# Attention output divided with dimensions on partitions, and the context's operands of layer 1 made during layer 0

## What was changed

Heads of 32 and 64: out_sb is no longer turned. VectorE takes the reciprocal of the whole 128x256 half of sums and multiplies it with the 128x256 half of numerators, both in SBUF, straight into the operand of the output projection; `turn_y(4)` goes (three attentions, four calls). The context of layer 1 is loaded during layer 0's feed-forward, normalised before VectorE takes its first up product, and turned and projected (`context_operands32`, 18 items taken out by ScalarE) while VectorE quantises the hidden activations, in place of `keep_busy(12)`. Its keys stay in four parts of arena, its values in big_v and yT.

```diff
                 if i == 0:
-                    events += [("O", n - 1)] * (0 <= n - 1 < len(chunks)) + [("V", n)] * (0 <= n < len(chunks))
+                    events += [("V", n)] * (0 <= n < len(chunks)) + [("N", n - 1)] * (0 <= n - 1 < len(chunks))
...
-                return probs[:, n * BANK:(n + 1) * BANK] if n < 8 else arena[:, n * BANK + 6144:n * BANK + 6656]
+                return probs[:, n * BANK:(n + 1) * BANK] if n < 8 else arena[:, n * BANK + 2048:n * BANK + 2560]
...
                     def turn_shift(n):
                         pe.wait_ge(parts_ready.sem, parts_ready.at(n + 1))
-                        turn_bank_free(("T", n))
+                        if n:
+                            pe.wait_ge(shift_ready.sem, shift_ready.at(n))
...
-                    def turn_out(n):
-                        pe.wait_ge(out_copied.sem, out_copied.at(n + 1))
-                        turn_bank_free(("O", n))
-                        for t in range(2 if D == 8 else 4):
-                            last = nc.tensor.transpose(ps[:, 7, tokens(t)], out_sb[:, n % 2, tokens(t)], ident)
-                        last.then_inc(*out_turned.up())
...
                         elif kind == "E":
                             act.wait_ge(summed.sem, summed.at(n + 1))
                             if n >= 2:
-                                act.wait_ge(out_turned.sem, out_turned.at(n - 1))
-                            cols = slice(0, S if D == 8 else 2 * S)
-                            nc.scalar.copy(out_sb[:, n % 2, cols], ps[:, 6, cols]).then_inc(*out_copied.up())
+                                act.wait_ge(out_done.sem, out_done.at(n - 1))
+                            nc.scalar.copy(out_sb[:, n % 2, :], ps[:, 6, :]).then_inc(*out_copied.up())
...
-                        elif kind == "O":
+                        elif kind == "N":
                             b, g = chunks[n]
-                            dve.wait_ge(out_turned.sem, out_turned.at(n + 1))
-                            turned = ps[:, 7, 0:S].rearrange("p (t j s) -> p t j s", t=2, s=slot)
-                            r_ = rden[:, :, 0:R]
-                            if D == 8:
-                                sums = turned[:, :, :, 8]
-                            else:
-                                sums = ps[:, 7, S:2 * S].rearrange("p (t j x) -> p t j x", t=2, x=slot)[:, :, :, 0]
-                            chain(dve, dve_step, nc.vector.reciprocal(r_, sums))
-                            into = y[g * R * D // 512]
-                            at = g * R * D % 512
-                            dst = into[:, 2 * b:2 * b + 2, at:at + R * D].rearrange("p t (j d) -> p t j d", d=D)
-                            rb = r_.unsqueeze(3).broadcast_to([P, 2, R, D])
-                            nc.vector.tensor_tensor(dst, turned[:, :, :, 0:D], rb, MUL).then_inc(*out_done.up())
-
-
-        masked = arena[:, 4096:6144].rearrange("p (u a q) -> p u a q", u=8, a=2)
+                            out, sums = out_sb[:, n % 2, 0:S], out_sb[:, n % 2, S:2 * S]
+                            dve.wait_ge(out_copied.sem, out_copied.at(n + 1))
+                            chain(dve, dve_step, nc.vector.reciprocal(sums, sums))
+                            nc.vector.tensor_tensor(outT(g)[:, b * S:(b + 1) * S], out, sums, MUL).then_inc(*out_done.up())
+
+
+        masked = arena[:, 6144:8192].rearrange("p (u a q) -> p u a q", u=8, a=2)
...
+        ctx_rows = x2[:, :, :].rearrange("p t c -> p (t c)").rearrange("p (t c) -> p t c", t=8)
+        ctx_normed = x3[:, :, :].rearrange("p t c -> p (t c)").rearrange("p (t c) -> p t c", t=8)
+        ctxnT = y[:, 0:2, :].rearrange("p a t -> p (a t)")
+
+        def project(bank, W, g, src):
+
+            for j in range(4):
+                last = nc.tensor.matmul(bank[32 * j:32 * j + 32, :], W[:, 4 * g + j:512:NH], src, start=True,
+                                        stop=True, tile_position=(0, 32 * j))
+            return last
+
+        context_keys = [arena[:, 4096:5120], arena[:, 5120:6144], arena[:, 10240:11264], arena[:, 11264:12288]]
+        context_values = [big_v[:, 2048:4096], yT[:, 4:8, :].rearrange("p g t -> p (g t)")]
+
+        def context_operands32(w):
+
+            def turned(bank, h):
+                if h == 0:
+                    nc.tensor.wait_ge(loaded[0].sem, loaded[0].at(0))
+                for t in range(4):
+                    last = nc.tensor.transpose(bank[0:64, tokens(t)], ctx_normed[:, 4 * h + t, :], ident)
+                return last
+
+            def turned_taken(bank, h):
+                return nc.scalar.activation(ctxnT[0:64, h * BANK:(h + 1) * BANK], bank[0:64, :], ACT.Identity,
+                                            bias=w("a2_lny_b", 64), scale=w("a2_lny_g", 64))
+            items = [("act", lambda bank, h=h: turned(bank, h), lambda act, bank, h=h: turned_taken(bank, h))
+                     for h in range(2)]
+
+            def keys(bank, g, a):
+                if g == a == 0:
+                    nc.tensor.wait_ge(act_freed.sem, act_freed.at(2))
+                return project(bank, w("a2_wk"), g, ctxnT[:, a * BANK:(a + 1) * BANK])
+            for g in range(4):
+                for a in range(2):
+                    items.append(("act", lambda bank, g=g, a=a: keys(bank, g, a),
+                                  lambda act, bank, g=g, a=a: nc.scalar.copy(context_keys[g][:, a * BANK:(a + 1) * BANK], bank)))
+            for t in range(8):
+                items.append(("act", lambda bank, t=t: mm(bank, ctxnT[:, tokens(t)], w("a2_wv")),
+                              lambda act, bank, t=t: nc.scalar.copy(context_values[t // 4][:, t % 4 * 512:(t % 4 + 1) * 512], bank)))
+            return items
...
-        def turn_y(groups, group0=0, bias=None, y=y):
-
-            items = []
-            for g in range(groups):
-                def product(bank, g=g):
-                    for t in range(NT):
-                        last = nc.tensor.transpose(bank[:, tokens(t)], y[:, t, tokens(g)], ident)
-                    return last
-
-                def take(act, bank, g=g):
-                    if bias is None:
-                        return nc.scalar.copy(yT[:, group0 + g, :], bank)
-                    return nc.scalar.activation(yT[:, group0 + g, :], bank, ACT.Identity, bias=bias)
-                items.append(("act", product, take))
-            products(items)
+        def turn_y(bias):
+
+            def product(bank):
+                for t in range(NT):
+                    last = nc.tensor.transpose(bank[:, tokens(t)], y[:, t, 0:P], ident)
+                return last
+            products([("act", product, lambda act, bank: nc.scalar.activation(yT[:, 0, :], bank, ACT.Identity, bias=bias))])
...
-            layernorm(xn, x, sync=begin(1))
+            def start(sp):
+                begin(1)(sp)
+                sp.dma_start(ctx_rows[:, :, :], dram["ctx"]).then_inc(*ctx_loaded.up(16))
+            layernorm(xn, x, sync=start)
+
+            def normalise_context(dve):
+                dve.wait_ge(ctx_loaded.sem, ctx_loaded.at(0))
+                statistics(dve, ctx_rows, 8, 64)
+                normalise(dve, ctx_normed, ctx_rows, 8, 64)
...
-            products(items)
+            products(items, vector_first=normalise_context, scalar_first=root_of_variance,
+                     meanwhile=lambda pool: nc.gpsimd.memset(ctxnT[64:P, :], 0.0))
             hq = arena[:, 6144:8192]
-            with together() as block:
-                @block.vector
-                def _(dve):
-                    quantise(dve, hq, [hid], w("s_in_down"), sg)
-
-                @block.tensor
-                def _(pe):
-                    pe.wait_ge(dve_step.sem, dve_step.at(dve_step.now - 2))
-                    keep_busy(12)
+            products(context_operands32(weights("L1x")),
+                     vector_first=lambda dve: quantise(dve, hq, [hid], w("s_in_down"), sg))
...
+                def outT(g):
+                    return y[:, g, :]
                 qT, kT, value, fold = rows32(w(pre + "wq"), w(pre + "wk"), w(pre + "wv"), xnT[:, :], kvT, Lk)
-                if causal:
-                    row_attention(32, Lk, qT, kT, value, [y], fold, later_only=True, vector_first=normalise_context,
-                                  scalar_first=root_of_variance)
-                else:
-                    row_attention(32, Lk, qT, kT, value, [y], fold)
-                turn_y(4)
-                project_out(w(pre + "li1"), 4, w(pre + "li1_b"), x3, None, src)
+                row_attention(32, Lk, qT, kT, value, outT, fold, later_only=causal)
+                project_out(w(pre + "li1"), 4, w(pre + "li1_b"), x3, None, src, outT=outT)
...
-            row_attention(64, CTX, qT, kT, value, [y, other_y], fold)
-            turn_y(4)
-            turn_y(4, 4, y=other_y)
+            row_attention(64, CTX, qT, kT, value, outT, fold)
```

(78 more changed lines are left out.)

5 lines of the change are left out of this document (removed).

## The program it belongs to

```python
# layer 1, H=16, D=32; first on x itself (later=True), then on the context
xn = _ln(x, lnx_g, lnx_b); yn = _ln(y, lny_g, lny_b)
q = einsum('bsc,hcd->bhsd', xn, wq); k = einsum('btc,hcd->bhtd', yn, wk); v = einsum('btc,hcd->bhtd', yn, wv)
a = softmax(einsum('bhsd,bhtd->bhst', q, k) * D ** -0.5)
if later: a = a * (key index > query index)      # after the softmax
o = einsum('bhst,bhtd->bhsd', a, v).transpose(0, 2, 1, 3).reshape(B, S, H * D)
x_out = x + o @ li1_w + li1_b
return x_out + gelu(_ln(x_out, ln3_g, ln3_b) @ li2_w + li2_b) @ li3_w + li3_b
# layer 2, D=64, on the context without layer norm
out = softmax(qh @ kh.T * 64 ** -0.5) @ vh;  return out.reshape(B, N, 1024) @ Wo + bo
# layer 0, feed-forward: three products, weights and inputs rounded to FP4 with block scales
hidden = silu(q4(x) @ q4(gate_w).T) * (q4(x) @ q4(up_w).T);  return q4(hidden) @ q4(down_w).T
```

## Where the time went without the edit

| | |
|---|---|
| median of 3 runs | 1045.7 us |
| profiled execution | 1049.21 us, span 1047.4 us |
| mean granted TensorE clock | 0.926 of 2.4 GHz |
| PE / PEld busy | 885.1 us (85%) / 523.4 us (50%) |
| DVE / ACT / POOL busy | 519.4 (50%) / 433.4 (41%) / 221.9 us (21%) |
| layer 0, quantising the hidden activations | 185.9 to 205.8 us, first PE work at 202.22 |
| layer 1, normalising the context before the first maxima | 241.4 to 245.7 us on DVE |
| layer 1, first attention | to 319.6 us |
| turn_y after it | to 323.9 us |
| layer 1, turning the context | 348.97 to 352.0 us |
| layer 1, products of the second attention | 357.96 to 376.3 us, 20 of them |
| layer 1, turn_y after the second attention | 470.7 to 474.06 us |
| layer 2, steady attention, 640 to 680 us | PE 39.90, DVE 21.57, ACT 16.84, POOL 23.57 us busy, clock 1.00 |
| layer 2, two turn_y | 734.7 to 743.0 us |

### Its profile

The page is one execution under the profiler, slowest core; times in us unless marked ns, Lnnn a source line. Parts: engine busy times, 40 slices in busy tenths (PEclk is TensorE's granted clock), DMA queues, the critical chain, the costliest instruction groups (busy, mean ns, idle before and its releaser), DMA issues. The chain is left out here.

```text
span 1047.4 us, 16751 instructions
## 1 busy us (share of the span) xinstructions
PE 885.1 (85%) x6397; PEld 523.4 (50%) x6403; DVE 519.4 (50%) x1259; ACT 433.4 (41%) x658; POOL 221.9 (21%) x291
## 2 busy tenths in 40 slices
PE   5898985357897689986989889999789798799798
PEld 3562443134655346654437356666645476244476
DVE  4686855745522466724522655553256313586322
ACT  3362762022433225543541434443248332177432
POOL 5200000002660018870000035555200400000000
PEclk9998995687878899999899999999899899899899
DMA  5820003050000000000400400000050030420000
GB/s 157 207 57 1 1 1 142 0 211 1 1 1 1 1 0 2 2 1 15 109 1 1 194 1 2 2 1 1 13 146 10 15 79 1 130 97 1 1 1 11
DMA packets 10350, 42.36 MB, mean 40 GB/s; under 512 B 2040, under 2 KB 6008, under 8 KB 8904
## 3 DMA queue, kind: packets, MB, share of 16 engines
q1 hardware_dynamic: 9968, 40.12, 12.3%
q10 hardware_dynamic: 304, 1.18, 0.4%
HBM read 37.10 MB, written 4.19 MB: 39 GB/s over the span
## 5 line engine op out<-in xcount | busy, mean ns | idle before, releaser
L292 PE MATMUL ps<-arena 96*128 96x256 bf16 (+4 forms) x1472 | 254.9, 408 | 7.8 <-PEq L105 3.2
L292 PEld LDWEIGHTS ps<-arena 32*128 32x128 f32 (+2 forms) x1472 | 162.3, 166 | 54.8 <-DVE negmax L705 19.1
L978 DVE TENSOR_REDUCE negmax<-ps 128x1 f32<-128x512 f32 (+1 forms) x160 | 106.3, 687 | 99.5 <-PE ps L292 98.6
L705 DVE TENSOR_REDUCE negmax<-ps 128x1 f32<-128x512 f32 (+1 forms) x192 | 125.8, 686 | 39.4 <-PE ps L292 37.0
L292 PE MATMUL ps<-onesb 128*128 128x512 bf16 x243 | 85.5, 471 | 68.2 <-PEq L105 45.5
L959 ACT ACTIVATE probs<-ps 128x512 f32<-128x512 f32 x140 | 79.9, 597 | 126.9 <-PE ps L292 126.7
L688 ACT ACTIVATE probs<-ps 128x1024 f32<-128x1024 f32 x96 | 97.6, 1019 | 37.7 <-PE ps L292 37.1
L292 PEld LDWEIGHTS ps<-onesb 128*128 128x128 bf16 x243 | 24.1, 111 | 109.8 <-issue 71.6
L292 PE MATMUL ps<-xnT,weights_odd 128*128 128x512 f32 x160 | 73.7, 593 | 2.2 <-PEq L105 1.4
L931 POOL TENSOR_TENSOR arena<-probs,consts 128x256 f32<-128x256 f32 x32 | 20.4, 636 | 230.1 <-ACT probs L959 230.1
L1717 ACT ACTIVATE probs<-ps,weights_odd 128x512 f32<-128x512 f32 x64 | 44.0, 687 | 58.7 <-PE ps L292 58.6
(11 more groups left out here) (266 smaller groups left out, 1279.0 us busy)
## 6 DMA issues: line engine op xcount, KB each, us to landing
weights_odd<-in_w_L1f SPq DMA_DIRECT2D x1, 5120.0 KB, 14.7
weights_odd<-in_w_L2f SPq DMA_DIRECT2D x1, 4954.0 KB, 15.9
weights_odd<-in_w_L3f SPq DMA_DIRECT2D x1, 4180.0 KB, 15.3
weights_even<-in_w_L1x SPq DMA_DIRECT2D x1, 3594.0 KB, 11.7
arena<-q_scratch SPq DMA_DIRECT2D x24, 96.0 KB
arena<-context_q_scratch SPq DMA_DIRECT2D x24, 96.0 KB
context_k_scratch<-yT SPq DMA_DIRECT2D x4, 384.0 KB, 3.6
weights_even<-in_w_L2x SPq DMA_DIRECT2D x1, 1056.0 KB, 8.0
```

The source lines that it names most:

```text
L292: return nc.tensor.matmul(out, lhsT, rhs, start=start, stop=stop, skip_group_check=skip)
L705: nc.vector.tensor_reduce(negmax[:, chunk % 2, t, j:j + per_bank], ps[:, n % 2, :].rearrange("p (a k) -> p a k", k=Lk), AX, MAX, negate=Tr ...
L978: nc.vector.tensor_reduce(into, scores, AX, MAX, negate=True).then_inc(*reduced.up())
```

## Measured

New time over old: 0.9682, so faster.

The kernel takes 1011.96 us (1009.61 to 1012.51), against 1046.47 us before in the same measurement: ratio 0.9682, 95% interval 0.9619 to 0.9745, a gain of 34.5 us. The prediction was 994 us, 976 to 1010.

A forecast was written before the change was run, and what follows sets the result against it. The prediction took TensorE, busy 85% of the span, as the bound. It summed 16 + 14.5 + 14.2 + 3 + 4.3 - 1.5 = 50.5 us, with the clock 1045.7 - 52 = 994 us, 8 times in 10 between 976 and 1010.

The forecast's parts named there:

- The operands: Layer 1's context: products 14.2 us, turning 3.0 and normalisation 4.3 leave the path, less 1.5 us in layer 0.
- The products in front of the second attention: Layer 1: the context's 16 keys and values products, 14.2 us, move beside layer 0's quantisation and just fit.
- The turning of the context: In front of layer 1's second attention: it goes too, 3.0 us.
- The cost there: Layer 0: the context's normalisation delays the gate and up products, counted at 1.5 us.
- The turn taken out of each chunk: All 32 attention chunks: 0.59 to 1.1 us of TensorE each, about 20 us, counted as 16.
- the last division: End of each attention: it gets longer, 0.5 us each, taken off the gain from the turn_y stages.
- the normalisation of the context: Layer 1's causal attention: it held back the first maxima by 4.3 us, and goes.
- The `turn_y` stages: After the attentions: stages of 4.3, 3.3 and 8.3 us go, less the longer last divisions, 14.5 us in all.
- The clock: Before the causal attention TensorE no longer pauses, so the clock may add a few us of gain.
- DVE's longer reciprocal: Each chunk: about 1.75 us, 2.1 with the product against 0.63, mostly beside the weighing; if all showed, 67 us back.

The follow-up runs named there:

- the short mask: The kernel after, with GpSimd's product with the mask in the causal attention over 8 of its 256 columns: 1005.81 us, ratio 0.9623.

## Looking back

### Why the prediction was wrong

The direction was right and the size was not: 52 us were forecast and 34.5 came. The main cause of the gain is the context's operands, which left the path in front of layer 1's second attention: with them alone, and the output turned and divided as before, the kernel took 1020.31 instead of 1046.62 us, 26 us less. The other half of the change, the division with dimensions on partitions, brought about 8 us more, where 30.5 had been forecast. The main cause of what was missing is TensorE's clock: where the change makes TensorE stand still for 3 to 4 us, the work behind the pause takes 10.3 us more (three projections 6.9 us, layer 0's turning and down product 3.4), and products of ones in the pauses took 10.2 us of this back. Next comes the turn in layer 1's chunks, whose removal gave little. Term by term, from the table of stages:

- **The operands (forecast 20 us, measured 26).** The products in front of the second attention went from 18.66 to 4.73 us, 13.9 us where 14.2 had been forecast. The turning of the context went (2.7 of 3.0 us). In layer 0 the operands kept TensorE for 16.3 us, where 18 had been forecast, and fit beside the quantisation, done 3.5 us before it. (The forecast had TensorE idle there for 17 of 20 us; the times that it read give 16.3 of 19.9.) The cost there was 3.1 us, not 1.5: `keep_busy`, products of ones on TensorE, had held the clock for the down product, and without it turning and product take 10.88 instead of 7.51 us. More came in the causal attention: with the operands alone it fell from 78.47 to 65.14 us, 13.3 us where 4.3 had been forecast. Of the difference, 3.9 us are the first two chunks and 4.7 us the last one, which ran at the lower clock before and mostly at 1.00 in this kernel. The forecast had it that TensorE no longer pauses in front of this attention. That is not enough as a reason: two kernels without that pause, both with products of ones in layer 0, had the low clock in the first chunks again.
- **The turn taken out of each chunk (forecast 16 us, measured 9.5 at most: 7.5, -0.2 and 2.2 us in the three attentions).** In layer 2 TensorE is the limit, busy for 39.9 of every 40 us before, and the chunk fell from 7.61 to 7.02 us, the whole turn; the stage lost 7.5 us. In layer 1's second attention the steady chunk fell from 10.02 to 9.64 us, since TensorE now waits 0.61 instead of 0.40 us for VectorE's parts of the maxima. The stage's end took that back (a stretch of 9.5 us in it ran at clock 0.82, before at 1.00, and the last division is 0.8 us longer, where 0.5 had been counted): 94.41 us before, 94.60 after. The two waits, before and after:

```profile
431.26 0.28 PE L856 MATMUL ps<-constb,row_parts 128*128 128x128 bf16 x2 [0.40 <-DVE row_parts L986]
...
407.31 0.29 PE L852 MATMUL ps<-constb,row_parts 128*128 128x128 bf16 x2 [0.61 <-DVE row_parts L972]
```

- In the causal attention the steady chunk stayed at 6.49 us, since the wait for GpSimd's masked weights rose from 0.38 to 0.96 us: the turns had cost nothing there. The stage fell by 6.5 us, 4.3 of them the normalisation of the context; the other 2.2 us came from the clock in its first chunks. Beside the kernel with the operands alone it lost 6.9 us (72.01 against 65.14), as the clock fell about 7 us earlier, and with products of ones in the turn's place it took 64.98 us. So work in the turn's place could keep the clock, but it did not always: in the kernel before, with the turns, the clock had fallen there as well, and the last 14.6 us ran at 0.50. Against the kernel before, this stage is no part of what was missing.
- **The `turn_y` stages, which turn the finished output for the projection (forecast 14.5 us, measured 8.7).** They went, with their 4.3, 3.0 (3.3 in the forecast) and 8.3 us. But TensorE now stands still for 3.2 us during the last division and the stage change, and the output projections take 7.38, 7.43 and 10.05 us instead of 4.75, 4.75 and 8.42. Before, `turn_y`'s own products had stood in this place, and the projections behind them ran at 1.00. With 7 and 13 products of ones in that pause the projections took 4.84, 4.75 and 8.41 us. The pause in the timeline of the kernel after:

```profile
312.27 0.58 ACT L952 COPY out_sb<-ps 128x512 f32<-128x512 f32 x1 [3.27 <-PE ps L856]
312.89 1.75 DVE L977 RECIPROCAL out_sb<-out_sb 128x256 f32<-128x256 f32 x1 [3.87 <-ACT out_sb L952]
314.68 0.42 DVE L978 TENSOR_TENSOR y<-out_sb 128x256 f32<-128x256 f32 x1
...
315.42 1.83 PE L294 MATMUL ps<-weights_even,y 128*128 128x128 f32 x7 [3.20 <-PEq L105]
```

ScalarE's copy, the reciprocal of 1.75 us and the product come one after the other, and the projection begins after 3.20 us in which TensorE did nothing.

- **The clock (forecast: a few us of gain).** This is the step that failed. The prediction named the pause that goes and not the four that come, in front of three projections and of layer 0's turning and down product. With TensorE kept busy at these four places the kernel took 1004.44 us, 7.5 us less, and with products of ones in the causal attention's chunks as well 998.07 us, 14 us less where 18 were missing. The second size that was wrong is the turn's: about 6.6 of its 16 us were counted for layer 1, and there the turns gave 2.1 us over the steady chunks of one attention and nothing in those of the other.
- **DVE's longer reciprocal (forecast: mostly hidden).** Right: it takes 1.75 us a chunk, and with a reciprocal over 8 of 256 columns the steady chunks of the three attentions were 6.49, 9.60 and 7.02 us against 6.49, 9.64 and 7.02. The last one of each attention shows: with the short one the kernel took 1006.19 us, 5.8 less.

In front of the projections the clock's level follows what TensorE did just before: it was 0.63 and 0.61 on average in projections of layer 1 that came after a pause of 3.2 us, and 1.00 in the one that came after products of ones (4.8 us, no such pause). In the second of these cases the clock had stood at 0.92 on average in the 6.6 us up to the projection, so that a low clock in the attention is not needed for it. Nor does a low clock there bring it about: with 7 products of ones in the pause, the end of the causal attention ran at 0.50 and the projection behind it at 0.97. The Trainium skill, "TensorE: Matmul & The Clock Gate", section "Loop structure matters more than you think", puts it so: "Whether your matmuls stay warm is determined by your loop nest". By that, the trace agrees: the same 32 products took 6.56 us of TensorE time after the pause and 3.81 us without it.

The Trainium skill, "VectorE: DVE Perf Modes", section "First, the fixed hardware budget", says that the reciprocal is an iterative divide with a repeat count. The trace is in line with it, with 1746 ns for 256 columns beside 425 ns for a product of 256 columns in the profile before; no run here shows the iteration itself.

What stays open: the clock in the causal attention is not settled by TensorE's work there alone. With products of ones only at the stage ends it ran at 0.50 for 18 us near its start, where the kernel after had it low for a few us only. Over all eight profiled kernels there is a pattern. The three whose turning and down product of layer 0 ran at full clock (7.51 us: the kernel before and the two with products of ones in that place) had 9.3 to 9.8 us from the first to the second weighing of the causal attention, and four of the other five had 6.49 us (the one with the short mask 5.71). What TensorE gains in layer 0 it may thus lose here again, but no run was made to test this, and each kernel has one profile.

### What to carry to other kernels

Work of TensorE that is taken out of a stage where it waits for another engine gave back no time here, and may cost the clock: read which wait takes its place, and what the granted clock is at the stage's end, in the kernel before as well. Where a change makes TensorE stand still in front of its own work, price that work at the lower clock, or fill the pause with products that nobody reads. An elementwise operation on more data was nearly free here beside a busy TensorE, but its last instance stands on the path.

### What the runs showed of the hardware

- In the causal attention of the kernel after, the clock fell to 0.50 at about 297 us, in a stretch in which the longest waits of PE that the timeline lists were 0.65 and 0.96 us. With the turns of the output (0.59 us in each chunk of 6.49 us, operands moved) and with products of no use in their place (0.82 us) it stood at 1.00 there. But in the kernel before, with the same turns and waits of 0.38 and 0.65 us, it fell too, at about 303 us.
- After a pause of 3.2 us, 32 small products took 6.4 to 6.6 us of PE time instead of 3.8. With 7 or 13 products of ones in the pause they took 3.8 to 3.9.
- The reciprocal on DVE costs 196 ns for 8 columns and 1746 ns for 256, about 6.25 ns a column.
